# Moving the combine of the first expert part into the second attention, and storing the output batch by batch

## The edit

- The first expert part ends once its results are in HBM. The second attention reads them back, two tiles (1 MB) to a transfer, into the region of the gate and up weights `Wgu`, and adds them to `X` there: the first batch's four tiles ahead of everything, the second's between the copies of the first key stack, the other eight tiles within the first batch's score units. The layer-norm statistics and the inverse roots are made in three parts in the same way (4, 4 and 8 tiles).
- `Wgu` is loaded again within the second attention, after batch 1's row maxima, and the second expert part waits for that load. The routing weights move to a buffer that outlives the stage.
- The second expert part stores the output by batches of four tiles, each when its sums are complete; the stage that stored all of it is gone.

```diff
-        self.weight, self.posi = buf("weight", [P, NT, K]), buf("posi", [P, NT, K], I32)
+        self.weight, self.posi = sb["weight"], buf("posi", [P, NT, K], I32)
...
-def attention_b(nc, sb, w_qkv, w_out):
+def attention_b(nc, sb, y_d, w_qkv, w_out):
...
+        y4 = sb["Wgu"][:, :, :, :].rearrange("p c e n -> p (c e n)")[:, 0:NT * K * D].rearrange(
+            "p (t k d) -> p t k d", k=K, d=D)
+        weight = sb["weight"]
...
+        back = [sem(f"back{t}") for t in range(NT // 2)]
+        part_sum, summed = sem("part_sum"), sem("summed")
+        ln_done, stats_ready, std0_ready = sem("ln_done"), sem("stats_ready"), sem("std0_ready")
...
+        LN_PARTS = [(0, TJ), (TJ, TJ), (2 * TJ, 2 * TJ)]
+        PAIR_AT = [3, 7, 11, 15]
...
+            y_v = y_d.rearrange("(t p k) d -> p t (k d)", p=P, k=K)
+
+            def take_back(i):
+
+                sp.dma_start(y4[:, 2 * i:2 * i + 2].rearrange("p t k d -> p t (k d)"), y_v[:, 2 * i:2 * i + 2, :]
+                             ).then_inc(back[i], 16)
+
+            for i in range(TJ // 2):
+                take_back(i)
             sp.dma_start(wqkv[:, :, :], w_qkv.rearrange("(c p) n -> p c n", p=P)).then_inc(w_in, 16)
             sp.dma_start(wout[:, :, :], w_out.rearrange("(c p) n -> p c n", p=P)).then_inc(w_in, 16)
+            for i in range(TJ // 2, NT // 2):
+                take_back(i)
 
             def batch(b):
 
@@ -1072,9 +1089,12 @@
                 sp.wait_ge(max_out, 16 * b + 16)
                 sp.dma_start(st[KS:KR, 0, :, :], sb["max_d"].rearrange("(a h) t -> a h t", a=3)).then_inc(max_rows, 16)
 
-            batch(0)
-            with sp.Fori(1, NB) as b:
+            for b in range(NB):
                 batch(b)
+                if b == 1:
+                    sp.wait_ge(summed, NT)
+                    sp.dma_start(sb["Wgu"][:, :, :, :], sb["gate_up_d"].rearrange("(c p) e n -> p c e n", p=P)
+                                 ).then_inc(sb["wgu_in"], 16)
...
-            act.wait_ge(stats_ready, 1)
-            act.activation(rstd[:, :], mv[:, :, 1], ACT.Sqrt).then_inc(std0_ready, 1)
+            def deviation(k):
+
+                first, n = LN_PARTS[k]
+                act.wait_ge(stats_ready, k + 1)
+                act.activation(rstd[:, first:first + n], mv[:, first:first + n, 1], ACT.Sqrt).then_inc(std0_ready, 1)
+
+            deviation(0)
...
+                if isinstance(b, int) and b == 0:
+                    deviation(2)
                 evac_out(act, b, NQ - 1)
...
                 evac_stack(act, 0, j)
+            deviation(1)
             turn(0, True)
...
-            for n in range(NT):
-                v.bn_stats(stats[:, n, :], X[:, n, :]).then_inc(bn_done, 1)
-            v.wait_ge(bn_done, NT)
-            for n in range(NT):
-                v.bn_aggr(mv[:, n, :], stats[:, n, :]).then_inc(bn_done, 1)
-            v.wait_ge(bn_done, 2 * NT)
-            v.tensor_scalar(mv[:, :, 1], mv[:, :, 1], EPS, None, ALU.add).then_inc(stats_ready, 1)
-            v.wait_ge(std0_ready, 1)
-            inverse_root(v, rstd, rt, mv[:, :, 1], rstd0_ready)
-            v.wait_ge(rstd0_ready, 5)
+            ln = Count(ln_done)
+
+            def add_pair(i):
+
+                for k in range(K):
+                    for t in (2 * i, 2 * i + 1):
+                        if k == 0:
+                            v.wait_ge(back[i], 16)
+                        else:
+                            v.wait_ge(part_sum, 2 * (K - 1) * i + 2 * (k - 1) + t % 2 + 1)
+                        v.scalar_tensor_tensor(out=X[:, t, :], in0=y4[:, t, k, :], scalar=weight[:, t, k:k + 1],
+                                               in1=X[:, t, :], op0=ALU.mult, op1=ALU.add
+                                               ).then_inc(summed if k == K - 1 else part_sum, 1)
+
+            def then(ins):
+
+                ins.then_inc(ln_done, 1)
+                v.wait_ge(ln_done, ln.next())
+
+            def statistics(k):
+
+                first, n = LN_PARTS[k]
+                v.wait_ge(summed, first + n)
+                for t in range(first, first + n):
+                    ins = v.bn_stats(stats[:, t, :], X[:, t, :])
+                then(ins)
+                for t in range(first, first + n):
+                    ins = v.bn_aggr(mv[:, t, :], stats[:, t, :])
+                then(ins)
+                m = mv[:, first:first + n, 1]
+                v.tensor_scalar(m, m, EPS, None, ALU.add).then_inc(stats_ready, 1)
+
+            def invert(k):
+
+                first, n = LN_PARTS[k]
+                y, t, m = rstd[:, first:first + n], rt[:, first:first + n], mv[:, first:first + n, 1]
+                v.wait_ge(stats_ready, k + 1)
+                v.wait_ge(std0_ready, k + 1)
+                then(v.reciprocal(y, y))
+                then(v.tensor_tensor(t, y, y, ALU.mult))
+                then(v.tensor_tensor(t, t, m, ALU.mult))
+                then(v.tensor_scalar(t, t, -0.5, 1.5, ALU.mult, ALU.add))
+                then(v.tensor_tensor(y, y, t, ALU.mult))
+
+            for i in range(TJ // 2):
+                add_pair(i)
+            statistics(0)
+            invert(0)
...
                 v.tensor_tensor(nms[:, :, 2, :], nmr[:, :, :], nms[:, :, 1, :], ALU.subtract).then_inc(nms_ready, 1)
+                first = isinstance(b, int) and b == 0
+                if first:
+                    invert(1)
                 u = 0
...
                         if more:
                             prepare(b + 1, u - 1)
+                        if first and u in PAIR_AT:
+                            add_pair(TJ + PAIR_AT.index(u))
+                        if first and u == PAIR_AT[-1] + 4:
+                            statistics(2)
                 if more:
                     for t in range(LATE):
                         prepare(b + 1, SLOTS + t)
...
+                if first:
+                    invert(2)
                 own.close()
...
             for t in range(SLOTS + LATE):
                 prepare(0, t)
             for j in range(TJ):
                 keys_stack(0, j)
+                if j < 2:
+                    add_pair(TJ // 2 + j)
+                if j == 2:
+                    statistics(1)
             turn(0, True)
...
-                pe.wait_ge(sb["wgu_in"], 16)
+                pe.wait_ge(sb["wgu_in"], 16 if out is None else 32)
...
                 sp.wait_ge(stored[q], 32 * NPAIR // RING)
+            if out is None:
+                return
             y_v = y_d.rearrange("(t p k) d -> p t (k d)", p=P, k=K)
+            out_v = out.rearrange("(t p) d -> p t d", p=P)
+
+            def put(b):
+
+                sp.wait_ge(summed, TJ * (b + 1))
+                sp.dma_start(out_v[:, TJ * b:TJ * (b + 1), :], X[:, TJ * b:TJ * (b + 1), :]).then_inc(put_out, 16)
+
             for g in range(NT // BACK):
                 for q in range(BACK):
                     if g >= 1:
@@ -1738,6 +1826,11 @@
                         sp.wait_ge(summed, BACK * (g - 1) + q + 1)
                     sp.dma_start(yk[q].rearrange("p (o k) d -> p o (k d)", o=1), y_v[:, BACK * g + q:BACK * g + q + 1, :]
                                  ).then_inc(back[q], 16)
+                    if g >= 1 and q % TJ == TJ - 1:
+                        put((BACK * (g - 1) + q) // TJ)
+            for b in range((NT - BACK) // TJ, NB):
+                put(b)
+            sp.wait_ge(put_out, 16 * NB)
...
+            if out is None:
+                return
             with v.Fori(0, NT // BACK) as g:
...
-def store(nc, sb, out):
-    with nc.semaphore("stored") as stored, nc.Block() as block:
-        @block.sync
-        def _(sp):
-            sp.dma_start(out.rearrange("(t p) d -> p t d", p=P), sb["X"][:, :, :]).then_inc(stored, 16)
-            sp.wait_ge(stored, 16)
-
...
+        sb["weight"] = buf("weight", [P, NT, K])
...
-        nc.clear_and_free_semaphores(attention_b(nc, sb, wqkv_b, wout_b))
+        nc.clear_and_free_semaphores(attention_b(nc, sb, y_d, wqkv_b, wout_b))
         nc.all_engine_barrier()
-        nc.clear_and_free_semaphores(experts(nc, sb, xs_d, y_d, down, "mix_b"))
+        nc.clear_and_free_semaphores(experts(nc, sb, xs_d, y_d, down, out, "mix_b"))
         nc.all_engine_barrier()
-        store(nc, sb, out)
```

More of the change, by code:

```diff
@@ L974, in attention_b @@
         dve_done = sem("dve_done")
-        bn_done, stats_ready, std0_ready, rstd0_ready = (
-            sem("bn_done"), sem("stats_ready"), sem("std0_ready"), sem("rstd0_ready"))
+        back = [sem(f"back{t}") for t in range(NT // 2)]
+        part_sum, summed = sem("part_sum"), sem("summed")
+        ln_done, stats_ready, std0_ready = sem("ln_done"), sem("stats_ready"), sem("std0_ready")
         xn_ready, xT_psum, xT_ready = sem("xn_ready"), sem("xT_psum"), sem("xT_ready")
@@ L1434, in attention_b, with experts @@
     return sems
-def experts(nc, sb, xs_d, y_d, down_d, tag):
+def experts(nc, sb, xs_d, y_d, down_d, out, tag):
     X, ps, const, Wgu = sb["X"], sb["ps"], sb["const"], sb["Wgu"]
```

(9 more changed lines are left out.)

## The computation

```python
def _L0_ffn_ref(hidden, router_w, expert_bias, gate_w, up_w, down_w, ...):
    flat = hidden.reshape(-1, Dd)
    scores = jnp.sqrt(jax.nn.softplus(flat @ router_w.T))
    _, idx = jax.lax.top_k(scores + expert_bias, K)          # K = 4 of E = 32 experts
    topv = jnp.take_along_axis(scores, idx, axis=1)
    topv = topv / (topv.sum(axis=-1, keepdims=True) + 1e-20)
    ...
    # out = sum over the 4 experts of topv * clamped_swiglu(flat, expert)
    out = out + _clamped_swiglu(flat, shared_gate_w, shared_up_w, shared_down_w)

x = x + _L0_attn_a_ref(_layernorm(x), ...)     # polynomial attention
x = x + _L0_ffn_ref(_layernorm(x), ...)
x = x + _L0_attn_b_ref(_layernorm(x), ...)     # softmax attention
x = x + _L0_ffn_ref(_layernorm(x), ...)
```

## The kernel as it stood

| | us |
|---|---|
| median of 3 runs | 1399.42 |
| lowest and highest | 1372.39, 1402.07 |
| the profiled execution's own time | 1380.83 |
| its span in the profile | 1378.9 |
| busy: PE, DVE, ACT, POOL | 1016.4, 755.8, 574.9, 434.0 |
| mean granted TensorE clock, share of full speed | 0.833 |
| gate weights' load in the first attention (8448 KB), issue to landing | 78.4 |
| DMA in the stretch 728 to 775, attention_b's first score units | 3 GB/s |

### Profiler output for the unedited kernel

How to read it: one execution, slowest core, us unless ns; L and a number is a source line. 1 busy time by engine, 2 the same in 40 slices (tenths; PEclk the granted TensorE clock), 3 DMA queues, 4 the chain that set the end, 5 groups by cost and what they waited for, 6 DMA issues and landing times. The chain is left out here.

```text
span 1378.9 us, 22919 instructions
## 1 busy us (share of the span) xinstructions
PE 1016.4 (74%) x6816; PEld 690.3 (50%) x6816; DVE 755.8 (55%) x2350; ACT 574.9 (42%) x1063; POOL 434.0 (31%) x469
## 2 busy tenths in 40 slices
PE   4798988996554899990467969869785455999960
PEld 2444544554332787880244635536444333878850
DVE  4656465434663556656672372633804763666637
ACT  2465555563540444540224706436163520444530
POOL 1313131210476355561401102002000673555650
PEclk8788897776567999995798989989986567999985
DMA  9999980003122444426000000000003223444526
GB/s 366 414 414 414 414 345 1 1 2 127 59 106 99 125 128 136 144 83 244 31 1 4 1 4 1 1 3 0 1 4 128 87 107 103 133 128 140 150 80 258
DMA packets 71539, 171.88 MB, mean 125 GB/s; under 512 B 12066, under 2 KB 41714, under 8 KB 70908
## 3 DMA queue, kind: packets, MB, share of 16 engines
q1 hardware_dynamic: 56072, 136.43, 27.1%
q0 software_dynamic: 15360, 34.13, 7.0%
HBM read 64.91 MB, written 113.97 MB: 130 GB/s over the span
## 5 line engine op out<-in xcount | busy, mean ns | idle before, releaser
L541 ACT ACTIVATE s_a_sb<-ps 128x1024 f32<-128x1024 f32 x96 | 84.4, 882 | 98.4 <-PE ps L714 98.3
L1665 POOL DMA_INDIRECT results<-rows_mix_a_sb,toi_mix_a_sb x96 | 94.7, 987 | 89.6 <-ACT rows_mix_a_sb L1602 71.0
L1665 POOL DMA_INDIRECT results<-rows_mix_b_sb,toi_mix_b_sb x96 | 95.4, 994 | 86.5 <-ACT rows_mix_b_sb L1602 67.9
L714 PE MATMUL ps<-qT_a_sb,kT_a_sb 32*128 32x256 f32 (+1 forms) x768 | 111.5, 415 | 8.3 <-ACT kT_a_sb L593 5.0
L1175 ACT ACTIVATE pr_b_sb<-ps 128x1024 f32<-128x1024 f32 x96 | 84.2, 882 | 62.7 <-PE ps L1295 49.5
L863 DVE TENSOR_TENSOR pr_a_sb<-s_a_sb 128x1024 f32<-128x1024 f32 x64 | 61.6, 962 | 83.9 <-POOL s_a_sb L504 81.4
L504 POOL TENSOR_SCALAR_AFFINE_SELECT s_a_sb<-s_a_sb 128x512 f32<-128x512 f32 x64 | 47.3, 739 | 173.9 <-ACT s_a_sb L541 173.9
L714 PEld LDWEIGHTS ps<-qT_a_sb,kT_a_sb 32*128 32x128 f32 x768 | 70.3, 213 | 50.7 <-issue 35.6
L1394 DVE TENSOR_REDUCE nm_b_sb<-ps 128x2 f32<-128x256 f32 (+3 forms) x128 | 94.2, 816 | 1.1 <-PE ps L1270 1.1
L1555 PE MATMUL ps<-Wgu_sb,xT_mix_a_sb 128*128 x384 | 94.2, 390 | 0.0
L1555 PE MATMUL ps<-Wgu_sb,xT_mix_b_sb 128*128 x384 | 92.2, 384 | 0.0
(11 more groups left out here) (364 smaller groups left out, 2339.0 us busy)
## 6 DMA issues: line engine op xcount, KB each, us to landing
dispatched<-wqkv_a_sb SPq DMA_DIRECT2D x4, 16896.0 KB, 94.4
xs_mix_a_sb<-dispatched SPq DMA_DIRECT2D x96, 132.0 KB
xs_mix_b_sb<-dispatched SPq DMA_DIRECT2D x96, 132.0 KB
Wgu_sb<-gate_up SPq DMA_DIRECT2D x1, 8448.0 KB, 78.4
Wd_mix_a_sb<-down SPq DMA_DIRECT2D x1, 4224.0 KB, 13.8
Wd_mix_b_sb<-down SPq DMA_DIRECT2D x1, 4224.0 KB
xT_all_mix_a_sb<-results SPq DMA_DIRECT2D x8, 512.0 KB, 7.1
rows_mix_a_sb<-results SPq DMA_DIRECT2D x8, 512.0 KB, 7.6
```

The lines of the kernel that those rows point to most:

```text
L541: act.activation(s2[:, u % 3, :, 0:w], scores[u % 2][:, :, 0:w], ACT.Square).then_inc(s_read, 1)
L714: mm = pe.matmul(scores[u % 2][:, i, 0:w], kT[r:r + 32, b % 2, chunk, i % 2, mt * P:(mt + 1) * P], qT[r:r + 32, b % 2, chunk, qc * 256 + o ...
L1665: pool.indirect_dma_start(y_d, CLS(ap=toi[:, p % RING, i:i + 1], axis=0), ys[:, p % RING, i, :], None, bounds_check=NRES - 1, oob_is_err=F ...
```

## Expected

The prediction took a serial stretch between the expert parts, TensorE idle 41.9 us, as the bound. Terms -25 + 2 + 3 - 4.5, about -25 us, from about 1391 gave 1366 us, range 1345 to 1381.

## Timing with the edit

Faster: a run takes 1.2% less time than it did.

The changed kernel takes 1361.23 us (median of 10 runs, 1357.33 to 1367.61). The kernel before, timed beside it, takes 1382.27 us (median of 10 runs, 1372.39 to 1402.07; its 1399.42 above came from three of these). The ratio is 0.9876, with a 95% interval of 0.9841 to 0.9911: faster by 1.2%, some 17 us. It compares the means without the slow runs, those over 1.5% above the same kernel's fastest (three of the kernel before, 1398.85 us and more), so it is not the quotient of the medians, which lie 21 us apart. The profiled execution's span went from 1378.9 to 1359.7 us, 19.2 us less.

A forecast was written before the change was run, and what follows sets the result against it.

The forecast's parts named there:

- the start: Time of the kernel before that the prediction started from: about 1391 us, between the profiled execution's neighbours, not the median.
- first normalised tile earlier: Between first expert part and second attention: first batch waits for 4 tiles, not 16; tile at about 643.5, 25 us earlier.
- four tiles between the key stack's copies: Second attention's key stack: pairs of 3.2 us meet 1.28 us of VectorE idle time, about 2 us lost.
- late square root, table changes and inversion at the end of the first batch: End of the second attention's first batch: late square root, ScalarE table changes and inversion cost 3 us.
- store by batches: End of the kernel: only the last batch's quarter of the output is left to store, 4 to 5 us less.
- the barrier ahead of the reads: After the first expert part: barrier, taken at 1.40 us, precedes the reads, issued at about 628.5; first tiles 4.8 us later.
- The additions in the gaps: Second attention: 12 tiles' additions, 19.2 us, move into gaps; four in the key stack, eight hidden in first batch's score units.
- The reload of the gate weights: Second attention: reloading 8,448 KB runs under attention, where the DMA queues moved 3 GB/s.
- The rival of the forecast: Second attention: 78.4 us reload holds later row maxima, additions stall TensorE; gain given back, about 1410 us; slower given 0.02.

## Afterwards

### Why the kernel became faster, and by less than the forecast sum

The cause of the gain is that twelve of sixteen tiles' additions and statistics left the serial stretch between the first expert part and the second attention. With all 16 tiles added there again, and everything else as changed, the kernel took 1.0045 times the time before, against 0.9876 with the deferral; the first normalised tile came 51.51 instead of 26.10 us after the last scatter of results.

The forecast was 1366 us (1345 to 1381), from a start of about 1391 and a gain of 25 us. Measured were 1361.23 us, in the range, and a gain of 19.2 us between the two traces (21 between the medians, 17 by the ratio). That the time came so near was partly luck: the start was 9 us above the ten runs' median before (1382.27 us), the gain 4 to 8 us too large, and the two errors work against each other. The gain of 1.2% was under the 2% that the forecast held slightly more likely to be passed (0.50) than not (0.48). The terms of the sum:

| step of the prediction | forecast, us | measured in the traces, us |
|---|---|---|
| first normalised tile earlier | -25 | -17.8 (668.91 to 651.09) |
| four tiles between the key stack's copies | +2 | +2.11, to the first row maximum |
| late square root, table changes and inversion at the end of the first batch | +3 | +1.17, from the batch's last exponential to the next batch's first row maximum (16.67 to 17.84) |
| store by batches | -4 to -5 | -5.34 |
| everything else | 0 | -0.28 from the first row maximum to that exponential, +0.96 up to the second part's last scatter, +0.19 ahead of the change |

**The step that failed was the barrier ahead of the reads, counted with the 1.40 us that VectorE had waited for it.** The reads were to go out at 628.5 and went out at 636.40, 7.9 us later; the first normalised tile, forecast for 643.5, came at 651.09, 7.6 us later. The 1.40 us were VectorE's wait when it came last to the barrier. What the barrier waits for is another matter: GpSimd ends its block with a DRAIN instruction that takes 7.91 us after the indirect transfers. In the kernel before, the same drain ran from 627.18 to 635.09 under the combine and cost nothing; the change took the combine away from above it. With the first four tiles read and added ahead of the barrier, the reads began 2.19 us after the last scatter instead of 11.41 us. The first normalised tile then still came 24.67 us after the last scatter instead of 26.10, as a fill on GpSimd (6.92 us) held VectorE behind the barrier. With that fill taken from GpSimd as well, the tile came 7.86 us earlier than in the changed kernel. So the missing 7.6 us are the drain. In the whole kernel's time neither of these two was told apart from the changed kernel (ratios of 0.9858 and 0.9832 to the kernel before, with intervals that reach past 0.9876). TensorE's wait for that tile, put at 41.9 us before the change as counted from the first read, was 48.37 us in the trace, and 30.37 us after the change: 18.0 us less.

**The additions in the gaps** were judged rightly. In the score units VectorE's idle 8.41 us took 3.25 us of additions and kept 4.23 us, and ScalarE's exponentials kept their pace (31.30 us over the same stretch of the batch in both traces). Between the key copies a pair of 3.24 us met 1.28 us of idle time, and the third copy came 4.30 us after the second instead of 2.51.

**The end of the first batch**, with its late square root and inversion, was put too high, at 3 us. ScalarE's rows there, from the timelines of the kernel before and of the changed one:

```profile
776.49 0.60 ACT L1175 ACTIVATE pr_b_sb<-ps 128x512 f32<-128x512 f32 x1 [0.42 <-PE ps L1295]
777.74 0.39 ACT L1020 ACTIVATE oT_b_sb<-ps 128x256 f32<-128x256 f32 x1 [0.65 <-PE ps L1030]
```

```profile
760.50 0.60 ACT L1200 ACTIVATE pr_b_sb<-ps 128x512 f32<-128x512 f32 x1 [0.42 <-PE ps L1323]
761.12 1.28 ACT L1144 ACT_TABLE_LOAD   x1
762.41 0.21 ACT L1144 ACTIVATE rstd_b_sb<-mv_b_sb 128x8 f32<-128x8 f32 x1
762.53 0.36 ACT L1026 ACTIVATE oT_b_sb<-ps 128x256 f32<-128x256 f32 x1
```

The table load of 1.28 us falls in part into the time in which ScalarE had waited for TensorE before (0.65 us ahead of the same copy), and the copy comes 2.03 us after the last exponential's start instead of 1.25. The inversion (1.0 us on VectorE, from 777.10 on) then stands right ahead of the next row maximum, which came 1.57 us after the start of the batch's last addition to the residual instead of 0.61. "ScalarE: Activation LUTs" of the Trainium skill, section "What ACT_TABLE_LOAD costs", gives 1283 ns for the load, and the trace agrees (1.28 us). The same section of the Trainium skill adds a drain of about 1380 ns to each switch; here the load began 0.02 us after the exponential's end and the square root 0.01 us after the load's, so the trace has the switch at 1.28 us. The table load back, at 776.63, ran while TensorE and VectorE were busy with the end of the batch.

**The reload of the gate weights** cost what was assumed, nothing that shows: 23.8 us from issue to landing, from 806.0 to 829.8, where the load in the first attention took 78.4 us. The rival of the forecast, a reload that holds the row maxima, did not come about: the next row maxima went out only at 895.50. The 0.96 us between the first batch and the second part's last scatter are spread too thin to be put down to anything.

**The store by batches** was right in kind and in size: with the store of the whole output put back alone, the stretch from the second part's last scatter to the end took 41.74 us instead of 37.03, 4.7 us more.

### What to carry to other kernels

Before work is moved from one side of a barrier to the other, look at what every engine does between its last instruction and the barrier: a drain that was hidden under another engine's work becomes the path when that work leaves. Read a barrier's price from the engine that arrives last once the change is made, not from the one that arrives last now. And issue ahead of the barrier what needs only the data, here the first reads, and then ask again what comes next: here it was a fill on GpSimd, and behind that the weights' load.

### What was not expected of the hardware

GpSimd's drain after indirect transfers takes 7.90 to 7.91 us in every expert part, though all its transfers had landed; in the attentions, without such transfers, it took 0.58 and 1.24 us. With 64 of the 160 transfers drained earlier it was just as long. What sets its length stays open.

A GpSimd fill of 3 partitions by 8192 elements takes 6.92 us and can hold a VectorE operation of four columns, here the addition of epsilon in the layer norm, nearly as long: 6.58 us instead of 0.17, with both ending together. The kernel before shows the same, smaller. Its addition of epsilon in the second attention took 1.88 us and ended with the fill, from its timeline:

```profile
660.54 6.92 POOL L1086 MEMSET st_b_sb<- 3x8192 bf16 x1
...
665.62 1.88 DVE L1344 TENSOR_SCALAR mv_b_sb<-mv_b_sb 128x16 f32<-128x16 f32 x1
```

The statistics (5.33 us for 16 tiles, partly beside the fill, and as long with all tiles added first, where the fill had ended) and the additions with two inputs (0.40 us each, from 641.25 on beside the fill in the changed kernel) were not held. In the score units, beside a GpSimd subtraction of two SBUF tiles, eight additions took 4.16 us instead of 3.25, and one of them 1.38 us where the median is 0.48:

```profile
739.56 4.16 DVE L1376 SCALAR_TENSOR_TENSOR X_sb<-Wgu_sb,weight_sb,X_sb 128x256 f32<-128x256 f32 x8
740.43 1.42 POOL L1114 TENSOR_TENSOR qk_b_sb<-qk_b_sb,stk_b_sb 128x512 f32<-128x512 f32 x1 [3.37 <-ACT stk_b_sb L1171]
```

"SBUF — State Buffer" of the Trainium skill, section "SBUF: two separate sides", says that VectorE and GpSimd share a pair of ports under an exclusive lock, kept for a whole instruction, and that a VectorE operation takes it in a two-port mode or with two SBUF inputs. With two SBUF inputs, that section of the Trainium skill says, it does so only against a GpSimd operation that reads SBUF. The additions agree with this: they ran on beside the fill, which reads nothing, and one was held beside the subtraction. That the addition of epsilon was held to the fill's end fits the lock; in which mode it ran, no row shows.
